# Two PSUM banks for the values of alternating groups, with the row maxima in SBUF

**Trace summary.** The page is one execution under the profiler, slowest core; times in us unless marked ns, Lnnn a source line. Parts: engine busy times, 40 slices in busy tenths (PEclk is TensorE's granted clock), DMA queues, the critical chain, the costliest instruction groups (busy, mean ns, idle before and its releaser), DMA issues.

```text
span 121.9 us, 3965 instructions
## 1 busy us (share of the span) xinstructions
PE 110.3 (90%) x1467; PEld 76.2 (62%) x1467; DVE 110.9 (91%) x427; ACT 93.0 (76%) x214; POOL 87.2 (72%) x147
## 2 busy tenths in 40 slices
PE   4899999999999999999999987999598989699770
PEld 1264457949769487694876955595467657383760
DVE  2899999889799997999979999899999999899992
ACT  4436893988979989799797997959477989499600
POOL 2186708979799697998999959798989547803340
PEclk9999999999999999999999999999999999999997
DMA  3996000000000000000000000000202022020204
GB/s 92 276 318 239 3 0 5 0 0 3 5 0 0 0 8 0 0 3 0 5 0 0 0 0 0 5 0 5 91 5 86 5 86 83 8 86 8 91 18 155
DMA packets 3186, 5.16 MB, mean 42 GB/s; under 512 B 480, under 2 KB 1120, under 8 KB 3168
## 3 DMA queue, kind: packets, MB, share of 16 engines
q1 hardware_dynamic: 2880, 4.79, 11.8%
q10 hardware_dynamic: 288, 0.13, 0.4%
HBM read 2.82 MB, written 2.10 MB: 40 GB/s over the span
## 4 chain that ended last, share of the span: by engine, by line
DVE 36%; ACT 19%; POOL 17%; issue 16%; PE 8%; DMA 2%; DVEq 0%; POOLq 0%
ACT prob L376 14%; DVE psQ L735 7%; POOL xn L505 5%; DVE h_both L786 5%; POOL root L493 4%; POOL rms L527 3%; DVE v_lo L762 3%; DVE xT_lo L711 3%; DMA x<-in_x 2%; ACT p_hi L382 2%; DVE x L813 2%; ACT xT_hi L361 2%; PE psS L1011 2%; DVE x L769 2%; DVE bn L680 2%
## 5 line engine op out<-in xcount | busy, mean ns | idle before, releaser
L505 POOL TENSOR_SCALAR xn<-x,nmean,rstd 128x128 f32<-128x128 f32 x58 | 26.0, 462 | 4.3 <-DVE rstd L779 3.7
L376 ACT ACTIVATE prob<-psS,nbias,scl 128x512 f32<-128x512 f32 x32 | 24.6, 775 | 2.1 <-DVE nbias L740 2.0
L511 POOL TENSOR_TENSOR p_lo<-prob,p_hi 128x512 f16<-128x512 f32 x18 | 20.8, 1160 | 3.6 <-ACT p_hi L382 3.6
L735 DVE TENSOR_REDUCE psQ<-psS 128x1 f32<-128x512 f32 x32 | 21.2, 687 | 0.0
L786 DVE SCALAR_TENSOR_TENSOR h_both<-h_both,psS 128x512 f16<-128x512 f16 x32 | 20.5, 678 | 0.1
L395 ACT ACTIVATE psS<-psS 128x512 f32<-128x512 f32 x32 | 17.9, 591 | 1.3 <-PE psS L1135 1.2
L402 ACT ACTIVATE h_both<-psS 128x512 f16<-128x512 f32 x32 | 17.6, 616 | 0.0
L493 POOL TENSOR_TENSOR root<-mv,p_half 128x8 f32<-128x8 f32 x8 | 13.1, 1642 | 0.7
L1134 PE MATMUL psS<-xT_hi,tern 128*128 128x512 f16 x32 | 12.2, 382 | 1.3 <-DVE h_both L786 1.3
L1098 PE MATMUL psO<-v_hi,p_hi 128*128 128x128 f16 x72 | 13.3, 219 | 0.0
L1099 PE MATMUL psO<-v_lo,p_hi 128*128 128x128 f16 x72 | 13.3, 219 | 0.0
(11 more groups left out here) (173 smaller groups left out, 316.3 us busy)
## 6 DMA issues: line engine op xcount, KB each, us to landing
x<-in_x SPq DMA_DIRECT2D x7, 256.0 KB, 5.8
out<-x SPq DMA_DIRECT2D x7, 256.0 KB, 2.1
ffn_w<-in_w_up_t SPq DMA_DIRECT2D x1, 256.0 KB, 4.3
ffn_w<-in_w_down_t SPq DMA_DIRECT2D x1, 256.0 KB, 4.7
out<-x SPq DMA_DIRECT2D x2, 128.0 KB, 1.7
w_nat<-in_w SPq DMA_DIRECT2D x1, 192.0 KB, 3.0
x<-in_x ACTq DMA_DIRECT2D x1, 128.0 KB, 3.0
x<-in_x SPq DMA_DIRECT2D x1, 128.0 KB, 2.8
```

What stands on the lines that cost most here:

```text
L376: nc.scalar.activation(prob[:, s % 2, j, :], psS[j][:, :], ACT.Exp, bias=nbias[:, j:j + 1], scale=scl[:, EXP_SCALE:EXP_SCALE + 1], accum_o ...
L505: last = nc.gpsimd.tensor_scalar(xn[:, n % 2, t * D:(t + 1) * D], x[:, n % GROUPS, t * D:(t + 1) * D], nmean[:, u, t:t + 1], rstd[:, u, t: ...
L511: nc.gpsimd.tensor_tensor(p_lo[:, s % 2, j, :], prob[:, s % 2, j, :], p_hi[:, s % 2, j, :], ALU.subtract).then_inc(plo_pool, 1)
L735: nc.vector.tensor_reduce(nmax[:, j:j + 1], psS[j][:, :], AX.X, ALU.max, negate=True).then_inc(max_done, 1)
```

**Old kernel.**

| what | value |
|---|---|
| time, median of 3 runs | 123.79 us (123.53 to 123.94) |
| the profiled execution: its time, its span | 124.06 us, 121.9 us |
| busy: PE, DVE, ACT, POOL | 90%, 91%, 76%, 72% of the span |
| granted TensorE clock | 0.993 |
| DMA over the span | 42 GB/s mean |
| chain that ended last: DVE, ACT, POOL, PE | 36%, 19%, 17%, 8% |

**Task.**

```python
def _L0_attn_ref(x, W, b):
    qkv = jnp.einsum('bsd,fd->bsf', x, W) + b
    q, k, v = jnp.split(qkv, 3, axis=-1)
    attn = jnp.einsum('bik,bjk->bij', q, k) / k.shape[-1]
    attn = jax.nn.softmax(attn, axis=1)
    return jnp.einsum('bij,bjk->bik', attn, v)

x = x + _L0_attn_ref(_layernorm(x, axis=-1), L0_attn_W, L0_attn_b)   # first half
x = x + _L0_ffn_ref(_layernorm(x, axis=-1), L0_ffn_w_up, L0_ffn_w_down)   # second half
```

**Change tried.** The values of odd groups go to psQ, those of even groups stay in psV, and project_values(n) waits for the reads of group n-2 in place of those of group n-1. psQ held the row maxima (nmax) in the first half; these become an SBUF tile. The first squares of the second half, which write psQ, get a wait for the division of the last group's values, which reads it.

```diff
-        nmax = psQ[:, 8:8 + TILES]
+        nmax = sb("nmax", [P, TILES])
...
+        def value_bank(n):
+            return psV if n % 2 == 0 else psQ[:, :].rearrange("p (t d) -> p t d", t=TILES)
...
             def project_values(n):
-                if n == 1:
+                if n == 2:
                     pe.wait_ge(vs_ready, 1)
-                elif n >= 2:
-                    pe.wait_ge(vlo_ready, splits(n - 1))
+                elif n >= 3:
+                    pe.wait_ge(vlo_ready, splits(n - 2))
+                out = value_bank(n)
                 for t in range(TILES):
...
-                    nc.tensor.matmul(psV[:, t, :], hi, wv_hi[:, :], start=True, stop=False)
+                    nc.tensor.matmul(out[:, t, :], hi, wv_hi[:, :], start=True, stop=False)
...
                 if g >= 1:
                     pe.wait_ge(meansq_ready, g)
+                else:
+
+                    pe.wait_ge(vs_ready, 2)
```

More of the change, by code:

```diff
@@ L387, in v_head @@
                 for t in range(P_SPLIT):
-                    nc.scalar.activation(v_hi[:, s % 2, t, :], psV[:, t, :], ACT.Copy, scale=rsums[:, t:t + 1])
-                nc.scalar.activation(v_s[:, s % 2, P_SPLIT, :], psV[:, P_SPLIT, :], ACT.Copy,
+                    nc.scalar.activation(v_hi[:, s % 2, t, :], value_bank(s)[:, t, :], ACT.Copy, scale=rsums[:, t:t + 1])
+                nc.scalar.activation(v_s[:, s % 2, P_SPLIT, :], value_bank(s)[:, P_SPLIT, :], ACT.Copy,
                                      scale=rsums[:, P_SPLIT:TILES]).then_inc(vhi_ready, 1)
@@ L753, in divide_values @@
                 nc.vector.scalar_tensor_tensor(
-                    out=v_s[:, s % 2, :, :], in0=psV[:, :, :], scalar=S_V * S_P / (S_N * S_W),
+                    out=v_s[:, s % 2, :, :], in0=value_bank(s)[:, :, :], scalar=S_V * S_P / (S_N * S_W),
                     in1=rsums[:, :].unsqueeze(2).to_broadcast([P, TILES, D]),
@@ L761, in v_rest @@
                 for t in range(P_SPLIT):
-                    last = nc.vector.scalar_tensor_tensor(out=v_lo[:, s % 2, t, :], in0=psV[:, t, :],
+                    last = nc.vector.scalar_tensor_tensor(out=v_lo[:, s % 2, t, :], in0=value_bank(s)[:, t, :],
                                                           scalar=rsums[:, t:t + 1], in1=v_hi[:, s % 2, t, :],
@@ L1061, in project_values @@
                     lo = xT_lo[:, n % 2, t * P:(t + 1) * P]
-                    nc.tensor.matmul(psV[:, t, :], hi, wv_hi[:, :], start=True, stop=False)
-                    nc.tensor.matmul(psV[:, t, :], hi, wv_lo[:, :], start=False, stop=False)
-                    last = nc.tensor.matmul(psV[:, t, :], lo, wv_hi[:, :], start=False, stop=True)
+                    nc.tensor.matmul(out[:, t, :], hi, wv_hi[:, :], start=True, stop=False)
+                    nc.tensor.matmul(out[:, t, :], hi, wv_lo[:, :], start=False, stop=False)
+                    last = nc.tensor.matmul(out[:, t, :], lo, wv_hi[:, :], start=False, stop=True)
                 last.then_inc(v_done, 1)
```

**Outcome.** The kernel now needs 1.9% more time.

The kernel became slower: 126.16 us median (125.64 to 126.53) against 123.8 us, ratio 1.019 with a 95% interval of 1.0144 to 1.0237. The profiled execution took 126.53 us with a span of 124.4 us, 2.5 us more than the span of before. The busy time of TensorE, ScalarE and GpSimd is within 0.2 us of before (110.3, 92.9 and 87.1 us); only VectorE's went up, from 110.9 to 113.3 us.

A forecast was written before the change was run, and what follows sets the result against it. The first half was taken as bound by an exchange between ScalarE and VectorE, with some GpSimd. Second bank 0 us, bias 0.01 us times 7 and maxima 0.2 us sooner were summed to 0 to -0.3 us: 123.7 us, range 123.1 to 124.2.

The forecast's parts named there:

- most likely no difference: Whole kernel: within 0.3% of before had chance 0.60, faster by over 0.3% 0.25, slower by over 0.3% 0.15.
- the price of moving the row maxima to SBUF: First half, VectorE: bias 228 ns from SBUF against 219 ns from PSUM, 0.01 us times 7, below the noise.
- The forecast's sum, 0 to -0.3 us: Whole kernel: second bank 0 us, bias 0.01 us times 7, shorter maxima perhaps 0.2 us; together 0 to -0.3 us.
- strongest way to a slower kernel: VectorE: SBUF makes each maximum and bias about 15 ns longer, adding 0.6 us over eight groups, 124.4 us; slower side 0.15.
- 0 us on the path: First half, TensorE: second bank removes a wait of about 0.17 us a group, 1.0 us over six, but nothing waits for it.
- the weighing would wait for the same value rest: First half, TensorE: value matmuls move ahead of the value rest, which the weighing right behind still awaits; little gained.
- set the pace: First half: waits from 20 to 75 us are ScalarE, VectorE and some GpSimd lines, TensorE no large item; 7.66 us a group.
- some 10 ns sooner: First half, VectorE: maxima may finish sooner without the write to PSUM; three a group give 0.2 us.

**Why the prediction was wrong.**

The forecast was 123.7 us and most likely no difference; the measured time is 126.16 us.

**The main cause.** The bias is what ScalarE's exponentials take in from the row maxima. In four of the eight groups the first bias, now a VectorE operation on two columns with its source and its result in SBUF, had to wait until GpSimd's subtraction of 512 columns was through. It took 0.79 to 0.83 us there in place of 0.22, 2.34 us more in sum, and the exponentials wait for it. In groups 6 and 7 the subtraction had only 0.04 and 0.35 us left when the bias started, and the bias took 0.23 and 0.37 us. With the maxima moved to SBUF and nothing else, the kernel took 126.84 us against 124.28 (ratio 1.0196); with the whole change but the bias in a form that does not wait, 124.08 us against 124.28 (ratio 0.9983). With the whole change and each subtraction cut into two halves of 256 columns, these biases took 0.45 to 0.49 us.

**The step that failed** is the price of moving the row maxima to SBUF, "One bias a group lies on the path: 0.01 us times 7". In its place the runs showed 2.34 us, in four groups. The step took the duration of an undisturbed operation for the price of the new operand place. That duration was right: the shortest bias from SBUF took 228 ns, the very number of the operation from SBUF that the price was read from, against 219 from PSUM. What was left out is that the operation got a new thing to wait for, and that in the trace of the kernel before GpSimd's subtraction ran from 43.18 to 44.34, straight across the bias at 43.57. The Trainium skill, SBUF — State Buffer, section Who interferes with whom, states that VectorE and GpSimd share a pair of SBUF ports, that a tensor_scalar from SBUF to SBUF may take that pair, and that the one that comes second waits for the whole instruction of the other. The four long biases agree, ending 0.02 to 0.03 us behind the subtraction; that it is this port pair which is held, no run here shows by itself.

The forecast's sum, 0 to -0.3 us, does not come out of its terms either: 0, +0.07 and -0.2 us give -0.13. This is small beside the 2.34 us.

**The slower side was seen too small.** The prediction's strongest way to a slower kernel gave each maximum and bias 15 ns more, which makes 124.4 us. The maxima became 12 ns shorter (687 to 675 ns over all 32), and the bias 570 to 610 ns longer where it waited. The form of that rival, a constant price per operation, was wrong, not only its size.

**The second bank was judged rightly.** The prediction counted 0 us on the path for it: with the wait of the bias gone, both banks in use gave a ratio of 0.9983 (0.9939 to 1.0026) and the same 7.66 us a group. The reason given was in part another one. The prediction held that the weighing would wait for the same value rest (the low half-precision part of the values, from VectorE); in the group looked at, the weighing went on and then stopped for 0.20 us at the matmul that needs GpSimd's subtraction. That ScalarE and VectorE, with some of GpSimd, set the pace and TensorE does not, as the prediction had it, is not shown: with the wait of the bias gone, the chain of waits that ended last ran along TensorE for 44% of the span, against 8% in the kernel before, at the same 7.66 us.

**The shorter maxima were of the size thought** ("some 10 ns sooner"), but the gain of 0.2 us is below what these runs can tell.

**What to carry to other kernels.**

Moving a small operand from PSUM to SBUF is not priced by the duration of the operation alone: look at what GpSimd runs at the moment when VectorE would start it, and count the rest of that instruction as a possible wait. If the operand must leave PSUM, a form of the operation that does not wait (here the one with a second, summed result and without the added constant, 0.21 us and 0.08 us to read it out) keeps the time. Shorter GpSimd instructions cut the wait, but have a price of their own: the kernel before with halved subtractions took 125.04 us against 124.28. An operation whose longest duration is several times its shortest is worth a look at the other engines' rows of that moment, before any mean is used.

**What the runs showed of the hardware beyond that.**

Not every GpSimd instruction held VectorE up. In the kernel after one bias started inside a normalisation of 128 columns, one inside a comparison of 512 columns, and two of VectorE's own normalisations, of the same kind (tensor_scalar from SBUF to SBUF), inside a power operation. The timeline of GpSimd, then of VectorE:

```profile
20.63 0.45 POOL L509 TENSOR_SCALAR xn<-x,nmean,rstd 128x128 f32<-128x128 f32 x1
...
21.91 1.56 POOL L520 TENSOR_SCALAR t_lt<-ffn_w,scl 128x512 f16<-128x512 f32 x1
...
55.51 1.64 POOL L497 TENSOR_TENSOR root<-mv,p_half 128x8 f32<-128x8 f32 x1
...
20.77 0.33 DVE L744 TENSOR_SCALAR nbias<-nmax,scl 128x2 f32<-128x2 f32 x1
...
22.31 0.30 DVE L744 TENSOR_SCALAR nbias<-nmax,scl 128x2 f32<-128x2 f32 x1
...
55.52 0.23 DVE L744 TENSOR_SCALAR nbias<-nmax,scl 128x2 f32<-128x2 f32 x1
...
56.26 0.59 DVE L709 TENSOR_SCALAR xn<-x,nmean,rstd 128x128 f32<-128x128 f32 x2
```

Beside the normalisation the bias ended at 21.10, 0.02 us behind it, so the subtraction is not the only instruction that holds it. Beside the comparison it took 0.07 us more than an undisturbed one and ended 0.86 us ahead of the comparison's end. Beside the power operation VectorE's two normalisations started 0.75 us and more into it and took 0.34 us each, the median of all six in that kernel. One of the six started inside a GpSimd normalisation and took 0.42 us, to 0.08 us behind it. The bias at 55.52 tells less, as it started within 0.01 us of the power operation, so that which came first is open. Here the measurement differs from the Trainium skill, SBUF — State Buffer, section Who interferes with whom, by which the one that comes second waits for the whole instruction of the other: the subtraction held the bias to its end, the comparison cost it 0.07 us, and the power operation did not hold VectorE's normalisations at all. What tells these instructions apart was not tried.
